# Attention scores in half-array products only, denominators from two unfolded sums, and expert 0 taken up block by block

**Trace summary.** The page is one execution under the profiler, slowest core; times in us unless marked ns, Lnnn a source line. Parts: engine busy times, 40 slices in busy tenths (PEclk is TensorE's granted clock), DMA queues, the critical chain, the costliest instruction groups (busy, mean ns, idle before and its releaser), DMA issues.

```text
span 1722.7 us, 28927 instructions
## 1 busy us (share of the span) xinstructions
PE 1602.0 (93%) x9896; PEld 690.3 (40%) x9896; DVE 1127.7 (65%) x1604; ACT 959.1 (56%) x1155; POOL 1337.7 (78%) x701
## 2 busy tenths in 40 slices
PE   3899988999799999999999999999999999999988
PEld 2798875666322222332232223223222322323336
DVE  6996565557666667666755776676677577677612
ACT  4000103333477776676666766676666676678752
POOL 5895223211499999999988998998899899899990
PEclk8999997999799999999999999999999999999999
DMA  2111101000100121112112111210210121111100
GB/s 79 37 24 29 40 21 28 20 18 11 24 13 13 16 41 16 17 14 38 14 16 39 16 16 13 41 13 13 40 16 13 15 42 17 13 24 27 16 4 25
DMA packets 60896, 40.16 MB, mean 23 GB/s; under 512 B 28720, under 2 KB 55888, under 8 KB 60752
## 3 DMA queue, kind: packets, MB, share of 16 engines
q1 hardware_dynamic: 60320, 38.10, 12.3%
q10 hardware_dynamic: 432, 0.21, 0.1%
HBM read 25.26 MB, written 4.37 MB: 17 GB/s over the span
## 4 chain that ended last, share of the span: by engine, by line
PE 64%; DVE 16%; issue 8%; DMA 6%; POOL 3%; ACT 3%; DVEq 0%; SPq 0%; POOLq 0%; ACTq 0%
PE ps L1377 20%; PE ps L1364 6%; DVE cmax L985 5%; PE ps L1325 4%; PE ps L1339 4%; PE ps L1263 3%; PE ps L1329 3%; DMA minus_max<-maxima 3%; DMA maxima<-m 3%; PE ps L1350 2%; POOL acc L524 2%; PE ps L1214 2%; PE ps L1156 2%; DVE osum L1006 2%; PE ps L1411 2%
## 5 line engine op out<-in xcount | busy, mean ns | idle before, releaser
L524 POOL TENSOR_TENSOR acc<-acc,pr 128x1024 f32<-128x1024 f32 x382 | 908.5, 2378 | 67.7 <-ACT pr L648 34.0
L985 DVE TENSOR_REDUCE cmax<-ps 128x1 f32<-128x1024 f32 x512 | 626.4, 1224 | 318.2 <-PE ps L1364 313.7
L648 ACT ACTIVATE pr<-ps 128x1024 f32<-128x1024 f32 x512 | 497.8, 1021 | 274.2 <-PE ps L1329 265.1
L1377 PE MATMUL ps<-pr,vt 128*64 128x512 f32 x2048 | 495.9, 604 | 11.5 <-DVE osum L1006 8.5
L658 ACT ACTIVATE ps<-minus_max 128x1024 f32<-128x1024 f16 x256 | 263.2, 1028 | 86.1 <-DMA minus_max<-maxima 79.4
L1364 PE MATMUL ps<-khh,qhh 64*128 64x512 f16 x1024 | 205.3, 397 | 35.8 <-DVE cmax L985 33.6
L1377 PEld LDWEIGHTS ps<-pr,vt 128*64 128x64 f32 x2048 | 129.3, 136 | 262.6 <-issue 223.3
L1325 PE MATMUL ps<-qhh,khl 128*128 128x512 f16 x512 | 198.0, 387 | 4.8 <-issue 4.8
L1329 PE MATMUL ps<-qlm,kh 65*128 65x512 f16 x512 | 196.0, 383 | 0.0
L524 POOL TENSOR_TENSOR acc<-pr 128x1024 f32<-128x1024 f32 x64 | 150.6, 2353 | 8.7 <-ACT pr L648 8.7
L1339 PE MATMUL ps<-qhh,khl 128*128 128x512 f16 x512 | 154.0, 382 | 3.5 <-ACT ps L658 3.0
(11 more groups left out here) (181 smaller groups left out, 1965.8 us busy)
## 6 DMA issues: line engine op xcount, KB each, us to landing
minus_max<-maxima SPq DMA_DIRECT2D x64, 128.0 KB, 3.9
share<-inverses SPq DMA_DIRECT2D x14, 512.0 KB, 5.9
qhh<-qhh SPq DMA_DIRECT2D x64, 64.0 KB, 1.9
qlow<-qlm SPq DMA_DIRECT2D x64, 64.0 KB, 1.9
scratch<-ukk SPq DMA_DIRECT2D x32, 96.0 KB, 1.9
sub<-scratch SPq DMA_DIRECT2D x64, 48.0 KB, 1.8
ew<-in_ew SPq DMA_DIRECT2D x24, 128.0 KB, 2.2
x<-in_x SPq DMA_DIRECT2D x4, 256.0 KB, 5.6
```

Source lines behind the costliest of these rows:

```text
L524: nc.gpsimd.tensor_tensor(acc[:, c % 2, :, :], first, pr[:, j, :, :], ALU.add).then_inc(pool_acc, 1)
L648: nc.scalar.activation(pr[:, j, :, :], ps[:, 2 * (j % 2):2 * (j % 2) + 2, :], ACT.Exp).then_inc(p_ready, 1)
L985: V.tensor_reduce(cmax[:, c % 2, i // 2, i % 2:i % 2 + 1], ps[:, at:at + 2, :].rearrange("p b c -> p (b c)"), AX.X, ALU.max).then_inc(mx_f ...
L1377: last = mm(ps[DK * a:DK * (a + 1), OB, :], vt[:, t, :], pr[:, t // 2, a, :], start=(t < 2), stop=(t >= KT - 2))
```

**Old kernel.**

| what | value |
|---|---|
| median of 3 runs (lowest to highest) | 1733.72 us (1733.39 to 1739.96) |
| the profiled execution: its time, its span | 1724.46 us, 1722.7 us |
| mean granted TensorE clock | 0.976 |
| busy: PE, DVE, ACT, POOL | 1602.0, 1127.7, 959.1, 1337.7 us |
| window 1000 to 1200 us: PE, DVE, ACT, POOL busy | 192.27, 134.27, 135.80, 185.20 us |
| one-hot products (L1384), first and last start | 490.5 and 1678.3 us |
| weight load of a 64-row product (L1364), mean | 109 ns |

**Task.**

```python
# L0 ffn: 8 experts (hidden 256), the best 2 of each token
scores = softmax(x @ gate_w.T)
top_scores, sel = top_k(scores, 2)
out[token] += (silu(x @ w1[e]) * (x @ w3[e])) @ w2[e] * top_score
# L1 attention: 16 query heads of 64, one key head, one value head
q = (x @ Wq + bq).reshape(B, S, 16, 64)
k = x @ Wk + bk
v = x @ Wv + bv
w = softmax(einsum('bshd,btd->bhst', q, k) / sqrt(64))
out = einsum('bhst,btd->bshd', w, v).reshape(B, S, 1024) @ Wo + bo
```

**Change tried.** All score products use 64 rows of the array: tile a of a step takes rows 0 to 63 for a = 0 and rows 64 to 127 for a = 1. For that the keys lie twice, once as high over low (`khl`) and once as low over high (`klh`, filled by DMA). The 65th row is replaced by a product of a constant (`ones16`) with `minus_max`. The folds on GpSimd are gone and TensorE sums the columns of both halves of `acc`. Expert 0 is taken up block by block as the normalised tokens come, the gate products and a rewritten ranking lie inside it, its weights are loaded and split earlier, and its results go to four PSUM banks.

```diff
-            sp.wait_ge(x_added, NB)
+            sp.wait_ge(qo_sbuf, SUB)
             def load_expert(e, s):
...
-                sp.dma_start(qlm[DK:DK + 1, c % RING, :], maxima).then_inc(max_in[c % 2], 16)
...
-            for b in range(NB):
-                cols = slice(BT * b, BT * (b + 1))
-                sp.wait_ge(kh_ready, b + 1)
-                sp.dma_start(khigh[DK:2 * DK, cols], khl[0:DK, cols]).then_inc(khigh_in, 16)
+            def swap_keys(b, half):
+                cols = slice(BT * b, BT * (b + 1))
+                sp.wait_ge((kh_ready, kl_ready)[half], b + 1)
+                sp.dma_start(klh[DK * (1 - half):DK * (2 - half), cols],
+                             khl[DK * half:DK * (half + 1), cols]).then_inc(keys_swapped, 16)
...
+            nc.gpsimd.memset(ones16[:, :], MSPLIT / DK)
...
             split_expert(0, 0, 0, True)
+            split_expert(1, 1, 0, True)
+            rsqrt_rows(2, 0)
             for b in range(NB):
+                if b < NB - 1:
+                    rsqrt_rows(2, b + 1)
                 pool.wait_ge(xhigh_ready, b + 1)
...
-            def fold(turn, c):
-                pool.wait_ge(pool_acc, turn * (HEADS * ADDS) + (c + 1) * ADDS)
-                nc.gpsimd.tensor_tensor(acc[:, c % 2, 0, :], acc[:, c % 2, 0, :], acc[:, c % 2, 1, :],
-                                        ALU.add).then_inc(folded, 1)
...
+            save_block(0)
+            save_block(1)
+            silu(0, 0)
+            save_block(2)
+            silu(0, 1)
+            silu(0, 2)
+            silu(0, 3)
+            save_block(3)
+            silu(0, 4)
+            silu(0, 5)
             act.wait_ge(w_in, W_REST)
             act.wait_ge(shift_ready, 1)
             nc.scalar.activation(probs[:, :, :], probs[:, :, :], ACT.Exp).then_inc(gate_exp, 1)
...
+            for n in range(1, 6):
+                hidden(0, n)
             dve.wait_ge(gate_psum, 1)
...
+            def first_of(places, values):
+                step(V.tensor_reduce(r1[:, :], values, AX.X, ALU.max))
+                step(V.tensor_tensor(pick[:, :, :], values, over_e(r1[:, :]), ALU.is_equal))
+                step(V.tensor_tensor(pick[:, :, :], pick[:, :, :], falling, ALU.mult))
+                step(V.tensor_reduce(r1[:, :], pick[:, :, :], AX.X, ALU.max))
+                step(V.tensor_tensor(places, pick[:, :, :], over_e(r1[:, :]), ALU.is_equal))
...
-            V.tensor_tensor(cmp_gt[:, :, :, :], other, own, ALU.is_gt)
-            step(V.tensor_tensor(cmp_eq[:, :, :, :], other, own, ALU.is_equal))
...
+            def first_expert():
+                transpose_xn(2, 0, 4)
+                transpose_xn(2, 1, 5)
+                pe.wait_ge(ew_in[0], 48)
+                pe.wait_ge(ew_split, 1)
+                for n in range(UP):
+                    if n % 2 == 0:
+                        pe.wait_ge(xlow_ready, n // 2 + 1)
+                    expert_up(0, n, 0)
+                    if n == 1:
+                        transpose_xn(2, 2, 6)
+                    if n == 3:
+                        transpose_xn(2, 3, 7)
+                    if n == 5:
+                        gates()
+                    if n % 2 == 0 and n > 0:
+                        expert_down(0, n // 2 - 1, 0, True)
...
+            def half_products(at, c, j, keys, queries, first=False, last=False, placed=False):
+                for a, cols in enumerate(key_tiles(j)):
+                    half = slice(DK * a, DK * (a + 1))
+                    done = mm(bank(at + a), keys[a][half, cols], queries[half, c % RING, :], start=first, stop=last,
+                              skip_group_check=placed)
+                return done
+            k_high, k_low = (khl, klh), (klh, khl)
             def scores(turn, c, j):
...
-                for a, keys in enumerate(key_tiles(j)):
-                    mm(bank(a), khl[:, keys], qhh[:, slot, :], start=True, stop=False)
...
-                    last = mm(bank(a), kh1[:, keys], qlm[:, slot, :], start=False, stop=True)
+                half_products(0, c, j, k_high, qhh, first=True)
+                half_products(0, c, j, k_low, qhh)
+                if j == 0:
+                    pe.wait_ge(low_doubled[c % 2], turn * (8 * HEADS) + 16 * (c // 2 + 1))
+                half_products(0, c, j, k_high, qlow)
+                if j == 0:
+                    pe.wait_ge(minus_in[c % 2], turn * (8 * HEADS) + 16 * (c // 2 + 1))
+                for a in range(2):
+                    half = slice(DK * a, DK * (a + 1))
+                    last = mm(bank(a), ones16[half, :], minus_max[half, c % 2, :], start=False, stop=True)
                 last.then_inc(st_ready, 1)
             def scores_high(turn, c, j):
...
-                for a, keys in enumerate(key_tiles(j)):
-                    mm(bank(2 + a), khl[:, keys], qhh[:, c % RING, :], start=False, stop=False, skip_group_check=True)
+                half_products(2, c, j, k_high, qhh, placed=True)
+                half_products(2, c, j, k_low, qhh, placed=True)
             def scores_low(turn, c, j):
...
-                mm(bank(2), kh1[0:DK, keys[0]], qlm[0:DK, slot, :], start=False, stop=True, skip_group_check=True)
-                mm(bank(3), khigh[DK:2 * DK, keys[1]], qlow[DK:2 * DK, slot, :], start=False, stop=True,
-                   skip_group_check=True).then_inc(st_ready, 1)
+                half_products(2, c, j, k_high, qlow, last=True, placed=True).then_inc(st_ready, 1)
...
             def denominators(turn, c):
-                pe.wait_ge(folded, turn * HEADS + c + 1)
-                sum_columns(c, [acc[:, c % 2, 0, :]])
+                pe.wait_ge(pool_acc, turn * (HEADS * ADDS) + (c + 1) * ADDS)
+                sum_columns(c, [acc[:, c % 2, a, :] for a in range(2)])
```

More of the change, by code:

```diff
@@ L84, in build @@
         ident16 = sb("ident16", [P, P], F16)
+        ones16 = sb("ones16", [P, P], F16)
         mask = sb("mask", [P, P])
@@ L90, in build @@
         minus_half = sb("minus_half", [P, NT])
-        earlier = sb("earlier", [P, EXPERTS, EXPERTS])
+        desc = sb("desc", [P, EXPERTS])
         wqkv = sb("wqkv", [P, 3 * P])
@@ L148, in build @@
         probs = sb("probs", [P, NT, EXPERTS])
-        cmp_gt = sb("cmp_gt", [P, NT, EXPERTS, EXPERTS])
-        cmp_eq = sb("cmp_eq", [P, NT, EXPERTS, EXPERTS])
-        rank = sb("rank", [P, NT, EXPERTS])
+        pick = sb("pick", [P, NT, EXPERTS])
+        first = sb("first", [P, NT, EXPERTS])
+        rest = sb("rest", [P, NT, EXPERTS])
         gatew = sb("gatew", [P, NT, EXPERTS])
         khl = sb("khl", [P, T], F16)
-        kh1 = sb("kh1", [DK + 1, T], F16)
         khh = sb("khh", [P, T], F16)
@@ L193, in build @@
          gt_psum, act1_ready, hid_ready, down_psum, down_added, kp_psum, khh_ready, kh_ready, kl_ready, vp_psum, v_copied, v_ready,
-         bo_added, q_psum, qh_ready, ql_ready, st_ready, p_ready, pv_done, pool_acc, folded, mx_ready, mx_free,
+         bo_added, q_psum, qh_ready, ql_ready, st_ready, p_ready, pv_done, pool_acc, mx_ready, mx_free,
          rowmax_ready, max_out, o_copied, o_added, den_psum, den_added, rden_ready, rden_out,
          share_in, spread, shifted, normed, pj_psum, ot_ready, tp_psum, wo_added, b2_added, ff_psum, ff_ready,
-         fo_psum, fo_added, y_out, klm_ones, wq_scaled, placed, khigh_in) = (sem(n) for n in """
+         fo_psum, fo_added, y_out, wq_scaled, placed, keys_swapped) = (sem(n) for n in """
             w_first w_in consts pool_step dve_step xn_ready xnT_psum xnT_ready var_ready rstd_ready ab_exp
@@ L210, in build @@
         q_doubled = [sem(f"q_doubled{b}") for b in range(2)]
-        max_in = [sem(f"max_in{b}") for b in range(2)]
         minus_in = [sem(f"minus_in{b}") for b in range(2)]
@@ L231, in build @@
         UP = 2 * NB
+        LOGITS = 6
+        DOWN0 = (4, 5, 7, LOGITS)
         NF = FF // P
@@ L363, in _ @@
             double_low(0, 1)
-            for b in range(NB):
+            def swap_keys(b, half):
                 cols = slice(BT * b, BT * (b + 1))
-                sp.wait_ge(kh_ready, b + 1)
-                sp.dma_start(khigh[DK:2 * DK, cols], khl[0:DK, cols]).then_inc(khigh_in, 16)
+                sp.wait_ge((kh_ready, kl_ready)[half], b + 1)
+                sp.dma_start(klh[DK * (1 - half):DK * (2 - half), cols],
+                             khl[DK * half:DK * (half + 1), cols]).then_inc(keys_swapped, 16)
+            for b in range(2):
+                swap_keys(b, 0)
+                swap_keys(b, 1)
+            for b in range(2, NB):
+                swap_keys(b, 0)
             place_max(0, 0)
+            for b in range(2, NB):
+                swap_keys(b, 1)
             attention(sp, head)
@@ L402, in _ @@
             nc.gpsimd.memset(minus_half[:, :], -0.5)
[L404 to L407, removed]
+            nc.gpsimd.memset(ones16[:, :], MSPLIT / DK)
+            for e in range(EXPERTS):
+                last = nc.gpsimd.memset(desc[:, e:e + 1], float(EXPERTS - e))
+            last.then_inc(consts, 1)
```

(154 more changed lines are left out.)

27 lines of the change are left out of this document (8 added, 19 removed).

**Effect.** New time over old: 0.9955, so close to no change.

| | before | after |
|---|---|---|
| median (9 runs each) | 1740.64 us | 1731.02 us |
| ratio of after to before, 95% interval | | 0.9955 (0.9937 to 0.9972) |
| profiled execution: time, span | 1724.46, 1722.7 us | 1733.33, 1731.6 us |
| busy PE, DVE, ACT, POOL | 1602.0, 1127.7, 959.1, 1337.7 us | 1570.9, 1124.6, 950.8, 1254.9 us |

About 0.45% faster, where 3% was forecast. The profiled execution of before was quicker than any of the nine timed here (1733.39 us at the least), so the two traces are read for what stands where, and not for the difference of their spans. TensorE's busy time fell by 31 us and GpSimd's by 83, and next to none of it reached the end.

A forecast was written before the change was run, and what follows sets the result against it. The prediction took TensorE and GpSimd, both nearly full in attention, to bound the kernel. From 1733.7 us it took 45 for the heads and 10 for expert 0, giving about 1679 us, range 1658 to 1704.

The forecast's parts named there:

- GpSimd's seven adds and fold: Attention head on GpSimd: seven adds of 2.38 us and a fold of 1.27, with gaps about 18.7 us.
- TensorE's 17.9 us: Attention head on TensorE: 17.9 us busy before the change, falling to 17.3.
- Half products cost one slot to a pair, and 0.9 us a head goes where full and half products met: TensorE in attention: half-array pair passes in 0.22 us; eight slots fall from 1.98 to 1.75 us, four times a head.
- The strongest way to the other side: Half-product weight loads no longer hide: 2.4 us more a head, kernel about 1830 us; slower by over 0.5% had chance 0.05.
- The second one-hot set adds 0.3 us: TensorE's column sums in attention: a second one-hot set adds about 0.3 us a head beside the first's 0.36.
- So a head falls from 18.85 to 18.1 us, 45 us in all: Attention stage: each head expected at 18.1 us, 0.7 less, about 45 us in all.
- TensorE's waits as a fixed rest: Attention: TensorE's waits for VectorE's maxima and the maximum's two DMAs (3.0 and 3.9 us) were to stay.
- The fold on GpSimd is part of what bounds the head: Attention on GpSimd: without the fold GpSimd alone could do a head in 17.4 us, 80 us less over the stage.
- Expert 0 begun early gives 10 us: Start of the experts: begun by blocks, expert 0 runs from about 259 us, taking in gates and ranking; 10 us gained.

**Why the prediction was wrong.**

**The outcome.** The change is a gain and a loss that nearly cancel, and the loss is mostly one VectorE instruction that waits for GpSimd. Beside a kernel before of 1731.47 us, the changed kernel took 1720.39 us, and the changed kernel with only GpSimd's fold put back (and one set of one-hot products) took 1700.94. So everything but the fold's removal is worth 30.5 us, and taking the fold away costs 19.5 of them. In the kernel before, taking away the fold alone made it 0.46% slower (1732.45 against 1724.03 us).

Where the time lies can be read from the starts of the 64 row maxima, one trace each; the kernel before was profiled in an execution of 1724.46 us, 7 us below its median beside the changed kernel. 28 of the 63 heads between them hold VectorE's product that normalises a pair of heads, two lie where the attention's loop turns, and 33 are left (us, summed):

| kernel | 28 with the product | 2 at the turns | 33 others |
|---|---|---|---|
| before | 529.4 | 46.6 | 622.4 |
| before, fold taken away | 535.6 | 48.6 | 625.8 |
| changed | 526.2 | 53.7 | 626.5 |
| changed, fold put back | 513.0 | 42.7 | 620.9 |
| changed, product replaced by a reduction | 507.7 | 54.8 | 623.2 |
| changed, a head's slack for the maximum | 524.4 | 54.9 | 605.4 |

**Why the fold's removal costs time in the changed kernel.** Mainly through that VectorE product. It has both operands in SBUF, and in the traces it waits for GpSimd's adds. The trace of the changed kernel shows it; first GpSimd, then VectorE, in order of time (start, length, what):

```profile
1111.54 5.11 POOL L529 TENSOR_TENSOR acc<-acc,pr 128x1024 f32<-128x1024 f32 x2
```

```profile
1112.22 2.21 DVE L1067 TENSOR_TENSOR osum<-share,osum 128x512 f32<-128x512 f32 x1
1114.36 1.21 DVE L1026 TENSOR_REDUCE cmax<-ps 128x1 f32<-128x1024 f32 x1
```

```profile
1115.62 0.41 PE L1429 MATMUL ps<-khh,qhh 64*128 64x512 f16 x2 [0.86 <-DVE cmax L1026]
```

The product starts 0.7 us into an add of 2.35 us and ends 0.55 us after that add, which ends at 1113.89; its shortest run is 0.68 us. GpSimd's next add is longer in turn: the two together take 5.11 us where the two before them take 4.80. VectorE's next reduction comes 1.5 us late, and TensorE stands 0.86 us for it. With the fold, the median product takes 1.78 us (1.25 in the trace of the first chip); without it 2.35. When the product was replaced by a reduction with one SBUF operand, which took 0.67 us each time, the kernel without the fold won 15.9 us and the one with the fold 0.5. So some 15 of the 19.5 us hang on this wait (each of the four times is known to about 4 us). In the heads that hold the product, row maxima of the changed kernel follow each other at 17.8 and 19.9 us in alternation, again and again; with the reduction in its place it is 17.1 to 17.7 and 18.6 to 19.5. Slack for the maximum does not help these heads (524.4 us instead of 526.2).

The Trainium skill (SBUF — State Buffer, section Who interferes with whom) says that a VectorE instruction with two SBUF inputs contends with a GpSimd instruction that reads SBUF, that such contention is an exclusive lock, and that `tensor_reduce` never contends on trn2. By that rule, the trace agrees: 0.68 to 2.78 us for the product, 0.674 to 0.679 for the reduction.

Why the product waits less with the fold in the changed kernel was not isolated, and the fold by itself does not spare it. In the kernel before, which has the fold, the product took 2.52 us in the median, and 2.40 with the fold taken away; so the wait does not explain the 8.4 us that the fold's removal cost there, whose cause stays open. In the changed kernel with the fold back, the lengths scatter (0.68 to 2.86 us); in the changed kernel they alternate between 2.2 and 2.8 us in nearly every pair, and in the kernel before mostly between 2.3 and 2.7. That the place of the product against the adds decides is a reading of these traces and was not tested by itself.

It follows that the 30.5 us are not the price of the half-array products alone. From the kernel before to the changed one with the fold back, the 28 heads with the product lose 16.4 us, the turns 3.9 and the 33 other heads 1.5. How much of the 16.4 us is the product's shorter wait is not known; the kernel before was not run with the product replaced.

**The other 4 us**, what the fold's removal costs when the product is replaced, were not split by a run. The traces of that pair show three terms: the second one-hot set, 0.21 us in each of 63 heads, 13 us of TensorE's time, of which not all need reach the end; the two heads where the attention's loop turns, 54.8 us without the fold and 46.4 with it; and against both, the stretch after the last row maximum, 70.2 us without the fold (1698.9 less 1628.7) and 76.4 with it (1697.8 less 1621.4). The stop at the turn, in the kernel before, in the changed kernel and in the one with the fold back, is this wait of TensorE, for which the profile shows no releaser (idle time in brackets):

```profile
906.90 0.60 PE L1325 MATMUL ps<-qhh,khl 128*128 128x512 f16 x1 [2.34 <-issue]
```

```profile
906.07 0.43 PE L1383 MATMUL ps<-qhh,khl 64*128 64x512 f16 x1 [2.99 <-issue]
...
909.54 0.58 PE L1383 MATMUL ps<-qhh,khl 64*128 64x512 f16 x1 [2.62 <-issue]
```

```profile
901.04 0.38 PE L1389 MATMUL ps<-qhh,khl 64*128 64x512 f16 x1 [2.43 <-issue]
```

The changed kernel stops twice at a turn, and its clock falls. In the windows below, the number after POOL's is the granted clock; the first three are of the changed kernel, the last two of the one with the fold back:

```profile
900.00:905.00 5.00, 3.08 (x30) 0.97 (x26) 2.74 (x3) 2.52 (x3) 4.84 (x3) 1.00 0.34 33
905.00:910.00 5.00, 1.32 (x6) 0.32 (x8) 0.00 (x0) 0.00 (x0) 1.47 (x1) 0.63 0.03 10
910.00:915.00 5.00, 5.00 (x21) 2.19 (x19) 1.22 (x1) 3.68 (x4) 1.51 (x1) 0.69 0.00 0
```

```profile
900.00:905.00 5.00, 3.96 (x24) 1.53 (x26) 1.23 (x1) 2.69 (x3) 3.63 (x3) 1.00 0.03 8
905.00:910.00 5.00, 4.68 (x32) 1.32 (x26) 3.65 (x4) 4.85 (x7) 3.89 (x2) 1.00 0.11 28
```

The head at a turn takes 26.9 us between row maxima, against 21.3 with the fold, and there are two such turns. With the product replaced the second stop is still there, so it is not that product's doing; why it comes was not found.

**Point by point.** The prediction bounded a head by GpSimd's seven adds and fold (18.7 us) and by TensorE's 17.9 us. The first is borne out: with the fold, folds follow each other every 18.3 to 18.7 us in most heads. The second was read low, as TensorE was busy for 192.27 of 200 us, 18.1 us of a head of 18.85.

- *Half products cost one slot to a pair, and 0.9 us a head goes where full and half products met.* Right: eight slots take 1.75 us where they took 1.98, four times a head, and the weight loads stayed hidden. The strongest way to the other side, weight loads that no longer hide, did not come. The Trainium skill (TensorEngine Tiling (Array Packing), section Key Properties) says that a change of tiling mode drains TensorE; by that rule, the trace agrees, with about 0.1 us at each such change.
- *The second one-hot set adds 0.3 us.* It added 0.21.
- *So a head falls from 18.85 to 18.1 us, 45 us in all.* This is the step that failed. (The 0.6 us that the prediction counts for TensorE gives 18.25 us and 38 us in all, not 45.) By row maxima, a head went from 19.02 us to 19.15 in the changed kernel and to 18.68 with the fold put back (one trace each, that of the kernel before being a quick one). TensorE and GpSimd did get their time back, but the estimate took TensorE's waits as a fixed rest. Two things set them. One is a loop around the maximum: products, VectorE's reductions, two DMAs of 2.98 and 4.41 us, the placing on ScalarE, 17.7 us in a head without new queries and 19.1 in one with them. With a head's slack in that loop the changed kernel took 0.9872 of the kernel before instead of 0.9952, and the trace puts the gain in the 33 other heads (605.4 us instead of 626.5). The other is VectorE's product that waits for GpSimd, for which the estimate had no term, though the trace of the kernel before shows it at 873 ns at its shortest and 2,524 in the median; replaced by a reduction, it gave back 15.9 us. The two heads at the loop's turns take 7 us more than in the kernel before (53.7 against 46.6). Slack and the replaced product were not run together, so whether both would bring the 18.1 us stays open.
- *The fold on GpSimd is part of what bounds the head.* Wrong as a source of time. GpSimd was nearly full (185.2 of 200 us), and taking 80 us from it still gave nothing: TensorE was as full (192.27 of 200 us), and the waits above stood beside them.
- *Expert 0 begun early gives 10 us.* The mechanism was right and the size off. The last expert product starts at 419.7 and 418.4 us in two traces of the changed kernel, against 423.4 before, so 4 to 5 us. The gate products and the ranking, 14 us from 279.12 to 293.25, were moved inside expert 0 but stayed on the chain, because VectorE works through the ranking between the hidden blocks that TensorE waits for.

**What to carry to other kernels.**

Where two engines and a loop of waits all stand at nearly the same height, taking work from one of them may give nothing, and can cost: it also moves that engine's instructions against those of its neighbours. Before counting on freed GpSimd time, look for VectorE instructions with two SBUF operands whose length varies from run to run of the same instruction; shortest and median in one line of the trace tell it (here 0.87 and 2.52 us before anything was changed). And follow the loop that carries a value from one iteration to the next, DMAs included, in the trace, rather than adding up an engine's busy time. When a head has several kinds, sum each kind by itself: here the slack helped one kind and the replaced product another.

**What the hardware showed that was not expected.**

- One VectorE product of 128x512 f32 took from 0.68 to 2.86 us by what GpSimd was doing; a reduction over the same 512 columns took 0.674 to 0.679 us beside the same adds.
- Pairs of half-array products, eight slots in a row with two weight loads to a slot (94 to 99 ns each in the mean in the changed kernel), kept a pitch of 0.215 us.
- At the turn of a loop TensorE stood for 2.3 to 3.2 us with no releaser in the profile, and in the changed kernel a second time for 2.3 to 2.6 us, some 3 us later. After the stops the granted clock was 0.63 and then 0.69 over 5 us each, with slots of the 1.2 GHz level (0.43 us apart), where the kernel with the fold back kept 1.00; in the kernel before one such stretch was granted 0.68.
